# Causal-mask matmuls as sixteen 32x32 pieces per chunk, and the attention steps written out

## The diff under test

Each 128x128 mask matmul becomes four with 32 rows of contraction and 32 output columns. The rows are those of the row group that the bank's scores came from, and each matmul adds 32 rows of the mask to 32 partitions of the bank, with a 32x32 block of the identity as weights. A chunk with both scores and maxima has sixteen in place of four. The mask constant is laid out anew: it has four times the columns, and it is cast to bf16 on ScalarE in step -3, not on VectorE in step -4. The loop over the steps is written out on all engines.

```diff
-        mask_b = asb("mask_b", [P, 2, 2, P], BF16)
+        mask_b = asb("mask_b", [P, 2 * HG, 2, P], BF16)
...
-            for s in range(-4, 3):
-                part(s)
-            with eng.Fori(0, (B - 7) // 3) as r:
-                for u in range(3):
-                    step(r * 3 + (3 + u), u, True, True, True, True, True, True, True, True)
-            for s in range(B - 4, B + 3):
+            for s in range(-4, B + 3):
                 part(s)
...
+                if isinstance(s, int) and s == -3:
+                    eng.wait_ge(consts, CONSTS)
+                    sc.copy(mask_b[:], mask_raw.rearrange("p (a c) -> p a c", c=P).unsqueeze(2).to_broadcast([P, 2 * HG, 2, P])).then_inc(sem("masks_cast"), 1)
...
-                    ve.tensor_copy(mask_b[:], mask_raw.rearrange("p (a c) -> p a c", a=2).unsqueeze(2).to_broadcast([P, 2, 2, P]))
...
+                def masks(banks, pair, kind):
+
+                    for jj in range(2):
+                        j = 2 * pair + jj
+                        rows = slice(j * HROWS, (j + 1) * HROWS)
+                        for b in range(HG):
+                            i = mm(corners(banks[b * HROWS:(b + 1) * HROWS, jj, :]), ident_b[rows, rows], mask_b[rows, kind * HG + b], start=False, stop=True)
+                    return i
...
                     if top:
-                        for jj in range(2):
-                            i = mm(corners(mx[:, jj, :]), ident_b[:], mask_b[:, 1], start=False, stop=True)
-                        i.then_inc(sem("max"), 1)
+                        masks(mx, 1 - pair, 1).then_inc(sem("max"), 1)
                     if core:
-                        for jj in range(2):
-                            i = mm(corners(st[:, jj, :]), ident_b[:], mask_b[:, 0], start=False, stop=True)
-                        i.then_inc(sem("st"), 1)
+                        masks(st, pair, 0).then_inc(sem("st"), 1)
...
+                    pe.wait_ge(sem("masks_cast"), 1)
...
+def by_rows(m):
+
+    return np.tile(m.reshape(HG, HROWS, P).transpose(1, 0, 2).reshape(HROWS, HG * P), (HG, 1))
...
-        "ident": np.eye(P, dtype=f), "rope": rope, "mask": np.concatenate([later, later.T], 1),
+        "ident": np.eye(P, dtype=f), "rope": rope, "mask": np.concatenate([by_rows(later), by_rows(later.T)], 1),
```

More of the change, by code:

```diff
@@ L170, in build @@
         raw = prob[:].rearrange("p a h c -> p (a h c)")
-        mask_raw, tri_raw = raw[:, 0:2 * P], raw[:, 2 * P:3 * P]
+        mask_raw, tri_raw = raw[:, 0:2 * HG * P], raw[:, 2 * HG * P:(2 * HG + 1) * P]
         ctxT = asb("ctxT", [P, 2, S])
```

## What the kernel has to compute

```python
scores = jnp.einsum('bhqd,bhkd->bhqk', q, k) / jnp.sqrt(jnp.float32(D_K))
causal = jnp.tril(jnp.ones((S, S), dtype=bool))
scores = jnp.where(causal, scores, -jnp.inf)
attn = _my_softmax(scores, axis=-1)     # exp(x - max) / (sum + eps)
ctx = jnp.einsum('bhqk,bhkd->bhqd', attn, v)
x = x + _L0_ffn_ref(_layernorm(x, axis=-1), ...)   # shared part + top-2 of 12 experts
```

## The kernel as it stood

| what | value |
|---|---|
| median time, 3 runs | 618.03 us (612.87 to 620.93) |
| profiled execution | 621.39 us, span 619.2 us |
| TensorE busy | 513.9 us, 83% of the span |
| VectorE busy | 424.0 us, 68% |
| ScalarE busy | 313.1 us, 51% |
| mask matmuls (mx and st) | 256 + 256, busy 53.6 + 51.9 us |
| one step, 151.40 to 168.80 | 17.40 us: TensorE busy 15.95, VectorE 14.34, ScalarE 10.78, granted clock 1.00 |

### One profiled run, no edit

One profiled execution on the slowest core, in us unless ns is written; L12 is line 12 of the kernel. 1 busy time (PEld: TensorE's weight loads), 2 busy tenths in 40 slices (PEclk: granted clock), 3 DMA queues, 4 the chain that ended last, 5 costly groups with the idle time before them and its releaser, 6 DMA issues. The chain is left out here.

```text
span 619.2 us, 16604 instructions
## 1 busy us (share of the span) xinstructions
PE 513.9 (83%) x4582; PEld 385.5 (62%) x4583; DVE 424.0 (68%) x1147; ACT 313.1 (51%) x667; POOL 302.8 (49%) x511
## 2 busy tenths in 40 slices
PE   3574999999999999999888866979999999999910
PEld 2242566666666666666554434569999999999910
DVE  4353478888888888888442436758887887878815
ACT  2103366666666666666454424426666666666610
POOL 5323144767676766766254262433444444434435
PEclk9997699999999999999676897969999999999975
DMA  8129111221122222222100019611122122122147
GB/s 233 59 64 333 46 55 59 70 79 64 66 69 76 74 69 76 71 74 78 37 28 24 13 44 382 184 30 39 49 59 59 49 57 55 49 63 55 37 149 258
DMA packets 43221, 53.15 MB, mean 86 GB/s; under 512 B 7489, under 2 KB 35206, under 8 KB 42800
## 3 DMA queue, kind: packets, MB, share of 16 engines
q1 hardware_dynamic: 32992, 36.24, 18.6%
q0 software_dynamic: 4960, 13.82, 6.7%
q10 hardware_dynamic: 5232, 2.63, 1.5%
HBM read 26.04 MB, written 12.14 MB: 62 GB/s over the span
## 5 line engine op out<-in xcount | busy, mean ns | idle before, releaser
L620 ACT ACTIVATE prob<-st 128x768 f32<-128x768 f32 x128 | 103.9, 811 | 118.8 <-PE st L1141 116.1
L784 DVE TENSOR_REDUCE m<-mx 128x6 f32<-128x768 f32 x128 | 122.3, 955 | 56.8 <-PE mx L1137 52.0
L579 POOL DMA_INDIRECT ydram<-yo,xr x75 | 74.1, 988 | 108.4 <-ACT yo L741 105.6
L1130 PE MATMUL st<-qk 26*128 26x256 f32 (+1 forms) x512 | 60.4, 313 | 31.5 <-ACT prob L620 14.5
L1130 PEld LDWEIGHTS st<-qk 26*128 26x128 f32 x512 | 42.0, 197 | 63.8 <-DVE m L784 26.3
L1134 PE MATMUL mx<-qk 24*128 24x128 f32 (+1 forms) x512 | 68.5, 347 | 10.0 <-DMA qk<-hl 5.2
L482 POOL DMA_INDIRECT routed<-pay,pos_i x64 | 65.2, 1018 | 18.8 <-issue 17.7
L730 ACT ACTIVATE gl<-fgl 128x384 f32<-128x384 f32 x75 | 39.4, 525 | 52.0 <-DVE fgl L1053 52.0
L1374 PE MATMUL pv<-we,actT 128*128 x450 | 62.4, 275 | 1.2 <-ACT actT L734 1.2
L1374 PEld LDWEIGHTS pv<-we,actT 128*128 128x128 f32 x450 | 60.6, 191 | 1.7 <-issue 1.7
L1159 PE MATMUL pv<-prob,vaug 128*18 128x256 f32 (+1 forms) x1024 | 59.5, 354 | 0.0
(11 more groups left out here) (165 smaller groups left out, 1193.8 us busy)
## 6 DMA issues: line engine op xcount, KB each, us to landing
qk<-hl SPq DMA_DIRECT2D x192, 64.0 KB
xr<-routed SPq DMA_DIRECT2D x77, 65.0 KB, 1.8
we<-in_we POOLq DMA_DIRECT2D x1, 4608.0 KB, 17.2
be_row<-in_be SPq DMA_DIRECT2D x1, 4608.0 KB, 20.0
be_row<-ydram SPq DMA_DIRECT2D x16, 256.0 KB, 5.2
we<-in_we SPq DMA_DIRECT2D x1, 2304.0 KB, 8.4
x2T_all<-x2T SPq DMA_DIRECT2D x16, 128.0 KB, 2.1
out<-be_row ACTq DMA_DIRECT2D x8, 256.0 KB, 3.6
```

What stands on the lines that cost most here:

```text
L579: gp.indirect_dma_start(out=ydram, out_offset=bass.IndirectOffsetOnAxis(ap=xr[:, k, D:D + 1].bitcast(U32), axis=0), in_=yo[:, k, :], in_of ...
L620: sc.activation(prob[:, c % 4], st[:, :, 0:PCOLS], ACT.Exp).then_inc(sem("exp"), 1)
L784: ve.tensor_reduce(m3[:, c // 4, first:first + 2, :], mx[:, :, 0:3 * P].rearrange("p b (k c) -> p b k c", k=3), AX.X, ALU.max, negate=True ...
L1130: mm(st[:, jj, cols], qk[rows, p, g, 1, keys], qk[rows, p, g, 0, kb * P:S], start=(kb == 0), stop=False)
```

## A guess before measuring

The prediction took the chunk's loop of scores, masks, exponential and next scores as the bound, VectorE close behind. Saving 1.0 us a step over some 16 steps gave 618 - 16 = 602 us, 8 in 10 between 591 and 616.

## On the chip

Slower: a run takes 2.2% more time than it did.

The changed kernel takes 637.09 us in the median of 4 runs (626.28 to 641.74), the kernel before 616.08 in the same series. The ratio is 1.022, with a 95% interval of 1.014 to 1.030; it leaves out two of the four runs, the profiled one among them, which lay over 1.5% above the fastest, and so is lower than the ratio of the medians. The change makes the kernel slower; whether by more than 2% the interval leaves open. The profiled execution took 638.53 us, with a span of 636.7. Over the four runs, the lower the mean granted clock of TensorE, the longer the time: 626.28 us at 0.869, 635.65 at 0.853, 638.53 at 0.847 and 641.74 at 0.840.

What follows compares the result with a forecast made beforehand.

Steps and rivals of the forecast that it cites:

- the 16 us of savings: Attention steps: 1.0 us saved a step over some 16 steps, taken off 618 us to give 602.
- The sixteen stream at once, some 0.2 us in place of 0.46: Masks of a chunk: sixteen small matmuls start nearly together like score matmuls, taking some 0.2 us in place of 0.46.
- Slower, if the weight loads pace the sixteen, 669 us: Masks: issue paces sixteen at 0.053 us each, 0.4 us more a chunk, 669 us; slower by over 2% given 0.11.
- A saving of 1.0 us a step after VectorE has taken its share: Attention step: 1.6 us saved by the exponential over eight chunks, of which busy VectorE lets 1.0 us through.
- All durations at the full clock: Attention steps: unstated assumption; the sum of 16 us saved has no term for a change of TensorE's clock.
- Writing out the loop removes little: Loop over the steps: only three rounds, and steps already written out run as fast, so little is saved.

## Review

### Why the prediction was wrong

The main cause: with the masks in 32x32 pieces TensorE's granted clock falls to 1.2 GHz in long stretches of the attention. Between 100 and 290 us its mean was 1.00 before and 0.87 after. Most steps that the clock left alone took 16.9 us, and those with a stretch at half clock 20 to 22. Eleven steps took 202.30 us; at 16.88 each they would take 185.7, so the low clock cost 16.6 us there, and the two profiled spans differ by 17.5. Beside this, the 16 us of savings that the forecast of 602 us rests on did not come even at the full clock.

That the masks do it, and not the written-out loop, is shown: the kernel with the loop alone written out, which differs from the changed one only in the masks, took 616.7 us at a clock of 1.00 there, the changed one 637.1 at 0.87. That full-array work holds the clock up is shown by giving it back: sixteen full-array matmuls added to each step of the changed kernel brought the mean to 0.99 (627.6 us; the added work is paid for, and the interval of the time overlaps that of the changed kernel, so it is the clock that shows it). The same columns in 32x32 pieces left it at 0.83 (673.9 us, in which the pieces' own work has a part of some 0.8 us a step), in one fall of 64.9 us.

What starts a fall is not settled. The profiles of the eight kernels have 17 falls between 100 and 290 us in all. Each begins in a wait of TensorE or within 3 us of its end; the wait was of 0.8 us or more for sixteen of them, and the other came behind two of some 0.5. The kernel before has no wait above 0.52 us there. But many waits start nothing: the changed kernel has seven of 0.98 us or more and three falls, and with the full-array filler there are eight of 0.87 to 0.91 and one fall. No run separates the waits that shorter masks open from the lighter work around them. That a fall lasts longer with small pieces rests on few falls, and without any mask two lasted 20.5 and 23.9 us.

Step by step:

- *The sixteen stream at once, some 0.2 us in place of 0.46.* Right in mechanism, and near in size: 0.26 us to the next work. The Trainium skill, "TensorE: Matmul & The Clock Gate", section "Measured speedup vs the span model", counts about 4 ns of issue for each further packed matmul; this trace agrees, with eight starts within 0.03 us.
- *Slower, if the weight loads pace the sixteen, 669 us.* The forecast's own way to slower did not come about. The kernel got slower in a way that it didn't name.
- *A saving of 1.0 us a step after VectorE has taken its share.* Wrong. At full clock most steps take 16.88 us with the small masks, and with the large ones and the same written-out loop eleven take 16.95 each: 0.07 us, in place of 1.0. TensorE is busy 14.7 us of the step in place of 16.0, and the 1.3 us became waiting. The trace shows where: in the sixth of the eight chunks the signals of the masks came 1.25 to 1.27 us after their start in seven of ten steps at full clock, and not 0.44 as in the other chunks, which holds exponential and maxima some 0.8 us back. With full-array masks of the same size there is no such delay: wherever the exponential waited for them, it began 0.42 us after their start. What holds the signal was not tried by a run, and stays open. The delay also bears on the clock: two of the changed kernel's three falls between 100 and 290 us come within 2.3 us of the wait of 1.0 us that it leaves on TensorE.
- *All durations at the full clock.* This was never said, and it was the step that turned the sign: the sum had no term for the clock, which cost 16.6 us in eleven steps. The rows before were all from a stretch at 1.00, with TensorE busy 15.95 of 17.40 us, and the sum took work off the engine as if the clock would not answer. It does: the kernel before without any mask took 615.2 us, the same as with them, at a clock of 0.88.
- *Writing out the loop removes little.* Right: 616.7 us, ratio 0.999 (0.995 to 1.003).

The small masks did worse in the loop (650.6 us) than written out (637.1); the two intervals, 1.038 to 1.064 and 1.014 to 1.030, don't meet. The trace shows where: TensorE stood still for 3.77 and 4.69 us as the second and third round of the loop began, and behind the longer pause the clock stayed at half for 58.0 us. What it waited for in these pauses the profile doesn't show; the kernel before, with the same loop, has none.

### What to carry to other kernels

Where TensorE is nearly full at the full clock, work taken off it is not simply time won: half of each mask left out, or all of them, moved this kernel by less than can be measured. Splitting the full-array mask matmuls into 32x32 pieces was worse: they stream faster, but the clock was at half for 47.8 of 190 us; price such a change at both clocks. To tell a lost clock from a lost wait, add full-array matmuls off the path and see whether the clock comes back. And look at what TensorE did just ahead of each fall: here it was a wait each time.

### What the runs showed of the hardware that was not expected

A busy TensorE does not always get its clock back soon. With the small masks in the loop it was busy 53.07 of 53.40 us at a mean clock of 0.56, and with small masks and 32x32 matmuls added to each step 60.00 of 60.00 at 0.54. The Trainium skill, "TensorE: Matmul & The Clock Gate", section "What's actually happening", has the clock set by how busy the engine has been of late. By that both stretches should have returned to 2.4 GHz soon, if busy means having a matmul in work; they did not, and here the measurement decides. That what the engine is busy with counts too is the likely reading, as with full-array matmuls added in place of the small ones the one fall between 100 and 290 us lasted 3.4 us and not 64.9.

The signal of a finished matmul can come late: some 1.26 us after the start of the mask matmuls in one chunk of most steps, 0.44 in the others, with no gap on TensorE's timeline between.

The mean clock of a whole span is no safe measure of this from one kernel to another. In the profile before it was 0.925, with the first 30 us shown at 1.00, yet there the pair of transposes at 15.32 us took 0.63 us, as the pair at 67.80 at half clock did, where those at full clock take 0.39. Stretches of the attention compare better.
